# Last stage of an eight-core fused network: weights loaded in two parts, tables made one visit later, heads copied in two halves

**Profiler page.** One profiled execution on the slowest core, in us unless ns is written; L12 is line 12 of the kernel. 1 busy time (PEld: TensorE's weight loads), 2 busy tenths in 40 slices (PEclk: granted clock), 3 DMA queues, 4 the chain that ended last, 5 costly groups with the idle time before them and its releaser, 6 DMA issues.

```text
span 1159.4 us, 25085 instructions; the slowest of 8 cores (1148.8 to 1159.4 us)
## 1 busy us (share of the span) xinstructions
PE 929.4 (80%) x10499; PEld 579.8 (50%) x10499; DVE 653.9 (56%) x1226; ACT 601.4 (52%) x1315; POOL 327.7 (28%) x409
## 2 busy tenths in 40 slices
PE   4576998788683878899499995788889899877875
PEld 4354444566551333345233442456657676655664
DVE  2783102885315999201676765557667667656763
ACT  2753223664217533421245673457767667666874
POOL 1012001012101000000422223546556646645641
PEclk9657998755696889899679998799978778899997
DMA  8000002000000000000223102131241513133120
GB/s 272 4 2 1 1 0 102 3 4 3 1 0 0 1 0 1 0 1 1 71 68 95 34 18 94 38 74 34 67 134 38 163 39 131 35 73 127 39 70 8
DMA packets 14577, 53.47 MB, mean 46 GB/s; under 512 B 2448, under 2 KB 5568, under 8 KB 13568
## 3 DMA queue, kind: packets, MB, share of 16 engines
q1 hardware_dynamic: 13744, 48.63, 14.3%
q10 hardware_dynamic: 720, 3.24, 0.9%
HBM read 31.29 MB, written 1.43 MB: 28 GB/s over the span
## 4 chain that ended last, share of the span: by engine, by line
issue 28%; PE 27%; DVE 16%; POOL 12%; ACT 7%; POOLq 5%; DMA 2%; DVEq 2%; ACTq 1%; SPq 1%
DVE arena L1233 5%; POOL arena L2208 4%; PE ps L1739 4%; POOL arena L2199 3%; PE ps L1322 3%; POOLq L2231 2%; PE ps L1353 2%; PE ps L1865 2%; PE ps L1760 2%; PE ps L1341 2%; DVE arena L2071 2%; PE ps L1788 2%; PE ps L1123 1%; ACT arena L1968 1%; ACT arena L1956 1%
## 5 line engine op out<-in xcount | busy, mean ns | idle before, releaser
L1739 PE MATMUL ps<-arena,pack_tern 128*128 128x512 f32 x228 | 127.6, 701 | 12.3 <-ACT arena L1940 7.1
L827 PE MATMUL ps<-arena,pack_tern 128*128 128x512 f32 x256 | 110.4, 593 | 3.1 <-DVE arena L870 3.1
L249 POOL TENSOR_SCALAR rstd<-mv 128x2 f32<-128x2 f32 (+1 forms) x23 | 5.3, 229 | 361.8 <-DVE mv L222 361.3
L1514 DVE TENSOR_REDUCE arena<-ps 128x1 f32<-128x512 f32 x128 | 82.4, 686 | 32.4 <-PE ps L1322 31.9
L2199 POOL TENSOR_TENSOR arena<-arena 128x1024 f32<-128x1024 f32 x38 | 89.6, 2358 | 24.4 <-DVE arena L2076 24.4
L1123 PE MATMUL ps<-arena,pack_const 128*128 128x512 f32 x128 | 68.2, 662 | 23.5 <-DVE arena L1233 23.4
L1460 ACT ACTIVATE arena<-ps 128x1024 f32<-128x1024 f32 x64 | 65.5, 1024 | 34.9 <-PE ps L1341 34.5
L1968 ACT ACTIVATE arena<-ps,arena 128x64 f32<-128x64 f32 x304 | 66.3, 331 | 32.2 <-DVE arena L2098 32.2
L827 PEld LDWEIGHTS ps<-arena,pack_tern 128*128 128x128 f32 x256 | 48.5, 190 | 65.1 <-issue 60.3
L1739 PEld LDWEIGHTS ps<-arena,pack_tern 128*128 128x128 f32 x228 | 46.6, 221 | 64.9 <-issue 45.9
L1233 DVE TENSOR_TENSOR_SCAN arena<-arena 128x1024 f32<-128x1024 f32 x32 | 71.4, 2279 | 7.9 <-PE ps L1123 4.3
(11 more groups left out here) (297 smaller groups left out, 2012.4 us busy)
## 6 DMA issues: line engine op xcount, KB each, us to landing
arena<-arena SPq DMA_DIRECT2D x57, 256.0 KB, 3.8
arena<-in_deep SPq DMA_DIRECT2D x5, 2649.5 KB, 11.4
pack_tern<-in_tern SPq DMA_DIRECT2D x2, 2888.0 KB, 14.0
arena<-arena SPq DMA_DIRECT2D x32, 128.0 KB, 2.3
arena<-scr_k SPq DMA_DIRECT2D x16, 144.0 KB
arena<-in_deep ACTq DMA_DIRECT2D x3, 662.5 KB, 3.9
arena<-in_mod SPq DMA_DIRECT2D x4, 384.0 KB, 7.9
arena<-scr_q SPq DMA_DIRECT2D x16, 72.0 KB
```

The lines of the kernel that those rows point to most:

```text
L827: last = T.matmul(m.ps[:, n % 8, :], w[:, k, j * P:(j + 1) * P], src[:, k, cols], start=k == 0, stop=k == HB - 1)
L1514: V.tensor_reduce(f.mp[n % 2][:, j:j + 1], m.ps[:, job_at(n, j) % 2, :], AX, ALU.max).then_inc(s["s_read"], 1)
L1739: last = T.matmul(m.ps[:, at + half, :], f.xa[:, f.at(t)], w.wqkv[:, j * INNER + half * BLK:j * INNER + (half + 1) * BLK], start=True, sto ...
```

**Timings so far.**

- profiled execution: 1161.35 us
- span of its slowest core (core 5): 1159.4 us
- spans of all cores: 1148.8 to 1159.4 us
- busy share of the span, PE / DVE / ACT / POOL: 80% / 56% / 52% / 28%
- mean granted TensorE clock, die 0 / die 1: 0.862 / 0.839
- first and last scaling of keys in the trace of the last stage (a POOL drain at L2231): 727.3, 1119.8 us
- DMA of the layer weights, KB each, median us from issue to landing: 2649.5, 11.4

**Reference program.**

```python
def attn_layer(x, Wqkv, qs, ksc, Wo):            # 16 heads of 64, window 32
    q, k, v = split(x @ Wqkv)                     # 3 * 1024 columns
    q = l2norm(q) * qs;  k = l2norm(k) * ksc
    q = q * cos * scale + rotate_half(q) * sin * scale
    k = k * cos * inv + rotate_half(k) * sin * inv
    return local_attention(q, k, v) @ Wo
def ffn_layer(x, g, bln, W1, b1, W2, b2):
    xn = (x - mu) / jnp.sqrt(var + 1e-05) * g + bln
    a, gate = jnp.split(xn @ W1 + b1, 2, -1)      # 2 * 341 columns
    return a * gelu(gate) @ W2 + b2
for i in range(6):
    x = attn_layer(shift_tokens(x), Wqkv[i], q_scale[i], k_scale[i], Wo[i]) + x
    x = ffn_layer(shift_tokens(x), ln_g[i], ln_b[i], W1[i], b1[i], W2[i], b2[i]) + x
```

**Modification.** The pack is reordered, so that q_scale and k_scale come first, next to the projection weights. The load of a layer is two transfers: `weights` (scales and projections, 3200 columns) and `rest` (2,099 columns). `weights(l + 2)` is asked for in the iteration with c = 3 of layer l, since its part of the buffer is then free; `rest(l + 1)` stays at c = 2. `tables(l + 1)` moves on POOL from after `normalise(i, 1)` at c = 2 to after `scale(i, 1)` at c = 3, ahead of `normed_tokens(i - 1)`. The copy of the heads is two instructions, each released by its half of the heads product, and the output product waits for each half. The semaphores of three early loads are merged to make room for the two new ones; their waits go from 16 to 48.

```diff
-    "deep": [("wqkv", 3072), ("wo", 8 * P), ("w1", 682), ("w2", 3 * P), ("b1", 6), ("b2", 1),
-             ("qs", 64), ("ks", 64), ("lng", 1), ("lnb", 1)],
+    "deep": [("qs", 64), ("ks", 64), ("wqkv", 3072), ("wo", 8 * P), ("w1", 682), ("w2", 3 * P), ("b1", 6), ("b2", 1),
+             ("lng", 1), ("lnb", 1)],
...
+def rest_there(layer):
+    return 16 * ((layer + 1) // 2)
...
     def outputs(t):
-        w = f.w[VISIT_AT[t][0] % 2]
-        pe.wait_ge(s["o_copied"], t + 1)
+        layer, c = VISIT_AT[t]
+        w = f.w[layer % 2]
+        if layer > 0 and not follows(t):
+            pe.wait_ge(s["weights_rest"][layer % 2], rest_there(layer))
         for k in range(QB):
+            if k % 4 == 0:
+                pe.wait_ge(s["o_copied"], 2 * t + k // 4 + 1)
             last = T.matmul(slot(m, *Y_SLOT), w.wo[:, k, :], f.oT[:, k, :], start=k == 0, stop=k == QB - 1)
...
     def copy_heads(t):
-        dve.wait_ge(s["heads"], 2 * t + 2)
-        V.tensor_copy(f.oT, m.ps[:, HEADS_AT:HEADS_AT + 2, :].rearrange("p a (i b) -> p (a i) b", b=P))\
-            .then_inc(s["o_copied"], 1)
+        for j in range(2):
+            dve.wait_ge(s["heads"], 2 * t + j + 1)
+            V.tensor_copy(f.oT[:, 4 * j:4 * j + 4, :], m.ps[:, HEADS_AT + j, :].rearrange("p (i b) -> p i b", b=P))\
+                .then_inc(s["o_copied"], 1)
...
         if here:
             pool.drain()
             scale(i, 1)
+            layer, c = VISIT_AT[i]
+            if c == QT - 1 and layer + 1 < DEPTH:
+                tables(layer + 1)
         if has_ffn(i - 1):
             normed_tokens(i - 1)
...
         if after:
-            layer, c = VISIT_AT[i + 1]
-            if c == QT - 1 and layer + 1 < DEPTH:
-                tables(layer + 1)
             clamp(i + 1)
...
     def weights(layer):
-        sp.dma_start(f.wbuf[layer % 2], m.d["deep"][layer]).then_inc(s["weights"][layer % 2], 16)
+        here = slice(0, f.projections)
+        sp.dma_start(f.wbuf[layer % 2][:, here], m.d["deep"][layer][:, here]).then_inc(s["weights"][layer % 2], 16)
+
+    def rest(layer):
+        here = slice(f.projections, f.columns)
+        sp.dma_start(f.wbuf[layer % 2][:, here], m.d["deep"][layer][:, here]).then_inc(s["weights_rest"][layer % 2], 16)
...
     weights(1)
+    rest(1)
     for t in range(VISITS):
         spread_values(t)
         layer, c = VISIT_AT[t]
+        if c == QT - 1 and layer + 2 < DEPTH:
+            weights(layer + 2)
         if c == QT - 2 and 1 <= layer and layer + 1 < DEPTH:
 
             sp.wait_ge(s["added"], EACH * layer)
-            weights(layer + 1)
+            rest(layer + 1)
```

More of the change, by code:

```diff
@@ L290, in gated_weights @@
 def gated_weights(nc, dve, m, l, wog, wo, blocks):
-    dve.wait_ge(m.loaded["l%d" % l], 16)
+    dve.wait_ge(m.loaded["l%d" % l], 48 if l >= 2 else 16)
     for b in range(BATCH):
@@ L923, in mole_tensor @@
     T = nc.tensor
-    pe.wait_ge(m.loaded["mole"], 16)
+    pe.wait_ge(m.loaded["mole"], 48)
     for t in range(TILES):
@@ L1101, in ssm_tensor @@
     T = nc.tensor
-    pe.wait_ge(m.loaded["l2"], 16)
+    pe.wait_ge(m.loaded["l2"], 48)
     n = 0
@@ L1292, in mha_tensor @@
     T = nc.tensor
-    pe.wait_ge(m.loaded["l3"], 16)
+    pe.wait_ge(m.loaded["l3"], 48)
     for half in range(2):
@@ L2274, in deep_sync @@
         layer, c = VISIT_AT[t]
+        if c == QT - 1 and layer + 2 < DEPTH:
+            weights(layer + 2)
         if c == QT - 2 and 1 <= layer and layer + 1 < DEPTH:
             sp.wait_ge(s["added"], EACH * layer)
-            weights(layer + 1)
+            rest(layer + 1)
 EXP_LN = "natural_log_exp_and_others"
-DEEP_SEMS = ("rotary", "weights0", "weights1", "ready", "tables", "qk_made", "products", "qk_squared", "sumsq",
+DEEP_SEMS = ("rotary", "weights0", "weights1", "weights_rest0", "weights_rest1", "ready", "tables", "qk_made", "products", "qk_squared", "sumsq",
              "rnorm", "rotated", "qk_turned", "turned", "scored", "maxima", "exped", "p_made0", "p_made1", "p_copied0",
@@ L2292, in deep_setup @@
     f.columns, f.cut = n, -(-n // WEIGHT_CUTS)
+    f.projections = 2 * DH + 3 * INNER
     f.wbuf = [m.arena[:, par * n:(par + 1) * n] for par in range(2)]
@@ L2382, in build @@
         m.xn = [m.arena[:, at:at + TOK].rearrange("p (a b) -> p a b", b=P) for at in xn_at]
-        m.loaded = {k: sem("loaded_" + k) for k in list(m.packs) + ["x", "mod0", "mod1"]}
+        m.loaded = {k: sem("loaded_" + k) for k in list(m.packs) + ["x", "mod0", "mod1"] if k not in ("l3", "mole")}
+        m.loaded["l3"] = m.loaded["mole"] = m.loaded["l2"]
         m.stage_done = sem("stage_done")
@@ L2428, in _ @@
             for name, loaded in m.loaded.items():
-                sp.wait_ge(loaded, {"tern": 32, "mod1": 16 * (LAYERS - 1)}.get(name, 16))
+                sp.wait_ge(loaded, {"tern": 32, "mole": 48, "l2": 48, "l3": 48, "mod1": 16 * (LAYERS - 1)}.get(name, 16))
         @block.tensor
```

**Forecast.** Bound by TensorE at clock 0.81, elsewhere by a chain ending in GpSimd's scaling, longest with tables; 1164.4 - 17.3 (tables) - 1 (fallen clock) - 1 (heads copy) = 1145 us, range 1139 to 1153.

**Outcome.** Run time went down by 1.6%.

The changed kernel takes 1144.51 us (median of 4 runs, 1142.56 to 1188.05) against 1163.39 us for the kernel before, measured beside it. The ratio is 0.9837, with a 95% interval of 0.9805 to 0.987: 18.9 us less. The profiled execution took 1143.0 us, and its slowest core (core 6) spans 1141.2 us. (The longest single times of both kernels, 1188.05 and 1215.14 us, are of executions with a lower clock on one die; the ratio leaves them out.)

The account below looks back on a forecast made before the run.

Parts of the forecast that it names:

- The tables leave the path: GpSimd's tables right in front of the scaling, five visits: all their cost goes, 4.9 + 4.0 + 3 x 2.8 = 17.3 us.
- The idle time is long enough: GpSimd ahead of the normed tokens: it stands idle for 7.14 us, more than the 3.1 us of tables.
- The scales loaded most of a layer earlier: Load of the tables' scales: coming earlier, it helps take GpSimd's 1.57 us wait off the path, within the 17.3 us.
- Halving the copy of the heads, 1 us: Heads copy before the output product: weight loads idle only 0.40 us; 0.1 to 0.2 us in ten visits, about 1 us.
- its case for the other side: Last stage: clock of 0.81 in some ten more visits, 0.7 us each, and 2.5 us instruction pauses in five layers: 1165 us.
- a granted clock of 0.81 as the bound of a visit without tables: Last stage, core 5: at clock 0.81 TensorE is the bound, 19.85 us busy in a visit of 20.43.
- 1 us for a fallen clock behind the long visits: Start of the visit after one with tables: no longer on a fallen clock, perhaps 1 us gained.
- the feared loss: Visits that now have a full clock: TensorE granted 0.81 there too, 0.7 us each in some ten visits.

**Why the prediction was right, and where a step was off.**

The time was forecast at 1145 us and measured at 1144.51 us, 0.9837 of the kernel before (0.9805 to 0.987). The main cause of the measured outcome is the place of the tables in GpSimd's order. In the kernel before they stood right in front of the scaling of queries and keys, on which all engines wait; after, they stand where GpSimd is idle. With this move alone the kernel took 0.9877 of the time before, 14.3 us less. The rest came with the copy of the heads in halves (the changed kernel without the halves took 0.9915 against 0.9837), and by another way than was forecast.

That the sum came within 1 us of the measured time is in part luck: the tables brought less than their term, the halves more than theirs.

- **The tables leave the path: right, and shown from both sides.** The tables moved alone, with nothing else changed, took 1148.44 us, 0.9877 of the kernel before, 14.3 us less. The changed kernel with the tables put back took 1170.03 us, 1.0047. In the traces the five visits with tables became shorter by 19.6 us together, in the mean of the cores, of 19.4 us in the whole stretch of visits; but with the tables moved alone they became shorter by 16.3 us, and the other 3.3 us came with the rest of the change. The forecast had 17.3 us: 4.9 and 4.0 us in two visits, 2.8 us in each of three. So this term was somewhat too large against 14.3 us of measured time. Its 2.8 us for 3.1 us of work without a wait for the load was right: with the tables put back and the load early, three such visits lasted 22.5 to 22.6 us against 19.7. It is the place and not the work that costs: with the tables made twice at the new place the kernel took 1142.9 us.
- **The idle time is long enough: right.** The forecast set 3.1 us of tables against 7.14 us of idle time. After the change 4.53 us of idle time were left behind the tables, and two makings of tables just fitted, with 0.29 us over.
- **The scales loaded most of a layer earlier: true, and worth nothing.** The forecast counted waits of 1.6 us for the load among what leaves the path, and they did leave it, but by the later place of the tables. With one late load and the tables moved no wait was seen on any core, and tables and halves without the split load took 0.9831 of the time before, as good as the whole change (0.9837). With the tables in their old place, and the load early and the heads in halves, the waits for the load were gone, but pauses of TensorE had grown from 10.3 to 15.1 us a core, and the kernel was no faster than before (1.0047). No run had the early load alone, so its share in that is argued from the pause that followed 5.5 us behind an early load.
- **Halving the copy of the heads, 1 us: mis-sized, and its mechanism was wrong.** The changed kernel with one copy again took 1152.31 us, 0.9915, 9 us more than the whole change; added to the moved tables the halves brought 5 us. The forecast looked at the 0.40 us by which the output product starts earlier. That was not it: undisturbed visits last 19.7 us either way, and the chain doesn't pass through the copy. The halves let VectorE's next work, the copy of the values, end sooner, so the transfers that spread the values start some 0.5 us earlier in relation to TensorE's stream. At a few fixed places in that stream TensorE stands still with no visible wait. At one of them it did so for 3.27 us beside a DMA share of 0.95, for 1.22 us with 0.5 us more lead of the transfers, and for 0.26 us with 2.8 us more. With one copy of the heads and the values copied ahead of it the kernel took 1145.36 us, 0.9827, although the output product starts there no earlier than with one copy ahead of the values (0.35 us before the scaling of keys, against 0.82 us with the halves). That the pauses are waits for instructions is shown by the packets: in all 351 pauses of over 0.8 us in the last stage of the eight profiles, one packet of instructions landed 1.2 to 1.7 us before TensorE went on. What holds the packet up is argued: the order of two copies moved the transfers and with them the pauses, but no run took the transfers away. With one copy the pauses sum to 13.8 us a core against 11.0, and the visits from the first to the last grew by 5.2 us, mostly those with a pause; the times say 9 us (0.0078), and the difference is not explained. The Trainium skill, in "Runtime: NRT & Kernel Launch", section "Instruction fetch mechanics", has each engine fetch its instructions by its own DMA queue, in blocks of 16 KiB, at a cost "mostly hidden". The trace agrees with the blocks: each of the 351 packets carried 16,384 bytes. Here the cost was not hidden: 8 to 15 us a core. The Trainium skill, in "DMA: Bandwidth & Descriptors", section "Issuing engines are not separate DMA queues", says that transfers of different engines run on the same 16 DMA engines and interleave. That fits a fetch that lands late beside 0.93 MB of other data.
- **A term that was missing: the pauses that remain.** The forecast took pauses only into its case for the other side. The kernel before has them too, and they hardly changed in sum, from 10.3 us a core before to 11.0 us after. But they changed places: one in the middle of the stage went from 0.91 us, on four cores, to 1.79 us on all eight (medians), and one near its end from 1.35 to 2.17 us, where a visit grew from 20.8 to 22.6 us.
- **The clock: a premise that held for half of the cores.** The forecast took TensorE at a granted clock of 0.81 as the bound of a visit without tables (20.43 us), gave 1 us for a fallen clock behind the long visits, and feared 0.81 in more of them. That clock was one of cores 4 to 7 in the profiled execution (mean 0.839 against 0.862 on cores 0 to 3), and in most other executions of the same kernel cores 4 to 7 had 0.857 to 0.862. Between 862 and 1008 us core 6 was granted 0.80 in the profile before and core 0 was granted 0.98; after, both had 1.00. Cores 0 to 3 ran most visits without tables in 19.7 us already before, and their stretch of visits became shorter by 18.3 us (385.1 to 366.8), that of cores 4 to 7 by 20.5 us (390.3 to 369.8). So some 2 us in the profiles of cores 4 to 7 are the clock's and not the change's; no run measured the term of 1 us by itself, and the feared loss stayed out. Why those cores had a lower clock in that execution is left open.

One thing is not explained: the first scaling of keys of the last stage came at 730.7 us in the profile before and at 734.3 us after, in the mean of the cores. The kernel with the tables alone, which changes nothing ahead of that stage, had it at 734.7 us. So the 3.6 us don't come from the change, as far as one profile of each can tell (the eight profiles span 730.7 to 736.4 us).

**What to carry to other kernels.**

Before work on an engine is made faster, ask whether it stands in front of what the others wait for. The same 3.1 us cost about 3 us a time in front of the scaling, 4 where a wait for the load came with them, and nothing, even doubled, in the same engine's idle time behind the scaling; moving the consumer also took away a wait for a load that seemed to ask for an earlier load. In a long unrolled program look for idle time of the busiest engine that ends with "issue" at a fixed instruction: here such places became longer when bulk transfers were issued some 5 us before them, and the order of two small copies that release the transfers was worth 0.0088 of the time, some 10 us (0.9827 against 0.9915 of the kernel before). Look at every such place after a move: the same order made one of them longer, from 1.96 to 3.53 us (medians of the cores).

**What the runs showed of the hardware that was not expected.**

- TensorE's pauses of over 0.8 us without a visible wait sum, in the last stage, to 7.9 to 15.1 us a core, in the mean, in the eight kernels (10.3 us in the kernel before, 11.0 in the changed one), with the same products in TensorE's stream in all of them. A single one reached 4.78 us, 5.5 us after a load of 1600 KB was issued. In each of the 351 pauses of this kind, one packet of instructions of 16,384 bytes landed 1.2 to 1.7 us before TensorE went on.
- A pause can cost more than itself. The visit with one of 3.27 us lasted 25.1 us on that core, against 19.7 us for an undisturbed one.
- 3.1 us of added GpSimd work in each of five visits, beside busy VectorE, made no difference: 0.983 (0.981 to 0.9849) against 0.9837.
